# Layers 1 to 3 of a graph network: four one-hot slots, and window turns, dense adds and node tiles two or three quads later

### What is the reference?

```python
def _mean_aggregate(x, src, dst, n_nodes):
    msg = x[src]
    summed = jax.ops.segment_sum(msg, dst, num_segments=n_nodes)
    deg = jax.ops.segment_sum(jnp.ones((src.shape[0],), x.dtype), dst, num_segments=n_nodes)
    return summed / jnp.maximum(deg, 1.0)[:, None]

def _sage_conv(x, src, dst, Wl, bl, Wr, n_nodes):
    return _mean_aggregate(x, src, dst, n_nodes) @ Wl.T + bl + x @ Wr.T

h = jax.nn.relu(_sage_conv(x, src, dst, W1l, b1l, W1r, n))
h = jax.nn.relu(_sage_conv(h, src, dst, W2l, b2l, W2r, n))
out = _sage_conv(h, src, dst, W2l, b2l, W2r, n)
x = _layernorm(x + out)
```

### Which lines change?

The relation table's room (128 partitions of it) is used in layers 1 to 3 for four one-hot slots where there were two. A window is turned three slots after its last quad and not one. A dense run is added one slot later, and the four runs start 0, 2, 4 and 6 slots later, with their units closer together. Node tiles start at least two slots apart and not one; their own rows are loaded five slots ahead and not three, into three buffers and not two, and are turned three slots ahead and not one. Layer 0 keeps its order.

```diff
-        rel_pairs = sb("rel_pairs", [RP, RK, 2, RW], F32R, pass0)
+        rel_pairs_all = sb("rel_pairs", [P, RK, 2, RW], F32R, pass0)
+        rel_pairs = rel_pairs_all[0:RP, :, :, :]
...
-            unit_slot = [3 + u * (groups - 3 - EARLY) // units for u in range(units)]
+            unit_slot = [3 + u * (groups - 3 - EARLY - 2 * (WD - 1)) // units + 2 * (u // NB) for u in range(units)]
...
-            TURN = 2 if first else 1
+            TURN = 2 if first else 3
+            HOTS = 2 if first else 4
...
-            ready = [max(last_quad(last_window[b]) + TURN + 1 if last_window[b] >= 0 else 0, added_slot[last_dense[b]] + 1 if last_dense[b] >= 0 else 0) for b in range(NB)]
+            ready = [max(last_quad(last_window[b]) + TURN + 1 if last_window[b] >= 0 else 0, added_slot[last_dense[b]] + 2 if last_dense[b] >= 0 else 0) for b in range(NB)]
...
-                start.append(max([ready[b]] + ([start[j - 1] + (3 if first else 1)] if j else []) +
+                start.append(max([ready[b]] + ([start[j - 1] + (3 if first else 2)] if j else []) +
...
+            def z_at(slot):
+
+                return [j for j in range(NB) if max(0, start[j] - 3) == slot]
...
-                    hot = sb(f"fhot{k}", [P, 2, GC, WIDE], F32, tmp)
+                    hot = (rel_pairs_all[:, :, :, :].rearrange("p k a f -> p (k a f)")[:, 0:HOTS * GC * WIDE]
+                           .rearrange("p (r c w) -> p r c w", r=HOTS, c=GC))
...
-                    HB = 2
+                    HB = 3
...
-                                    if max(0, start[j] - 3) == s:
+                                    if max(0, start[j] - 5) == s:
                                         load_h(j)
...
-                            for w in turned_at(slot + 1):
+                            for w in [w for w in range(windows) if last_quad(w) + first == slot]:
...
-                                for j in at(s, -1):
+                                for j in z_at(s):
                                     act.wait_ge(s_hT, j + 1)
...
-                            if g >= 2:
-                                dve.wait_ge(s_seg, g - 1)
-                            dve.tensor_tensor(hot[:, g % 2, :, :],
+                            if g >= HOTS:
+                                dve.wait_ge(s_seg, g - HOTS + 1)
+                            dve.tensor_tensor(hot[:, g % HOTS, :, :],
...
-                            window_hots(0)
+                            for g in range(min(HOTS - 1, groups)):
+                                window_hots(g)
...
-                                if s + 1 < groups:
-                                    window_hots(s + 1)
+                                if s + HOTS - 1 < groups:
+                                    window_hots(s + HOTS - 1)
...
-                                if s in added_slot:
-                                    add_dense(added_slot.index(s))
+                                if s - 1 in added_slot:
+                                    add_dense(added_slot.index(s - 1))
...
-                                last = pe.matmul(seg_bank[w % 2][:, 0:sum_cols], hot[:, g % 2, c, :],
+                                last = pe.matmul(seg_bank[w % 2][:, 0:sum_cols], hot[:, g % HOTS, c, :].bitcast(F32),
...
-                                for j in at(s, -1):
+                                for j in z_at(s):
                                     z_turn(j)
```

### What does the profiler show before the change?

How to read it: one execution, slowest core, us unless ns; L and a number is a source line. 1 busy time by engine, 2 the same in 40 slices (tenths; PEclk the granted TensorE clock), 3 DMA queues, 4 the chain that set the end, 5 groups by cost and what they waited for, 6 DMA issues and landing times. The chain is left out here.

```text
span 3891.2 us, 51950 instructions
## 1 busy us (share of the span) xinstructions
PE 3184.7 (82%) x17101; PEld 2455.1 (63%) x17101; DVE 1928.7 (50%) x4709; ACT 820.8 (21%) x1761; POOL 2796.0 (72%) x2819
## 2 busy tenths in 40 slices
PE   5599989989899985888888857878887678888886
PEld 4588878878888873555655545656555555565654
DVE  7788888888888873322222223322222343232324
ACT  1144444444444431200000011100000111000000
POOL 3277777777777755777777757777777577777775
PEclk6599999999999997999999989999999899999998
DMA  3355656556566544544555446545454465555553
GB/s 120 100 149 155 167 157 165 162 162 164 165 162 168 157 135 141 175 147 148 153 154 152 137 133 184 154 141 160 145 153 141 129 188 161 155 159 156 167 151 110
DMA packets 327112, 591.86 MB, mean 152 GB/s; under 512 B 62187, under 2 KB 234362, under 8 KB 326842
## 3 DMA queue, kind: packets, MB, share of 16 engines
q0 software_dynamic: 132192, 362.95, 33.7%
q1 hardware_dynamic: 191133, 223.06, 18.2%
q10 hardware_dynamic: 3517, 2.48, 0.2%
HBM read 531.72 MB, written 56.54 MB: 151 GB/s over the span
## 5 line engine op out<-in xcount | busy, mean ns | idle before, releaser
L1358 POOL DMA_INDIRECT frows<-table_h,src_idx x1776 | 1782.0, 1003 | 638.2 <-issue 529.3
L1827 PE MATMUL bank<-frows,fhot 128*128 128x256 f32 x3552 | 929.8, 408 | 434.6 <-DMA frows<-table_h,src_idx 433.3
L1827 PEld LDWEIGHTS bank<-frows,fhot 128*128 128x128 f32 x3552 | 689.1, 202 | 619.9 <-issue 514.9
L1358 POOL DMA_INDIRECT rows_arena<-table_scaled_x,src_idx x782 | 772.2, 987 | 301.2 <-issue 297.2
L1580 DVE TENSOR_TENSOR fhot<-iota_w,dst_local 128x512 f32<-128x512 f32 x444 | 305.9, 690 | 1026.0 <-PE bank L1827 1019.7
L1867 PE MATMUL bank<-fcounts,rows_arena 128*128 128x456 bf16 x3528 | 762.8, 362 | 15.7 <-DVEq L1671 15.7
L1808 PE MATMUL bank<-rel_pairs,ftype_hot 125*128 125x258 f32 x4688 | 662.4, 296 | 40.2 <-ACT ftype_hot L1485 40.2
L1808 PEld LDWEIGHTS bank<-rel_pairs,ftype_hot 125*128 125x128 f32 x4688 | 611.1, 196 | 52.4 <-issue 40.7
L1867 PEld LDWEIGHTS bank<-fcounts,rows_arena 128*128 128x128 bf16 x3528 | 351.5, 100 | 349.9 <-issue 43.6
L1827 PE MATMUL bank<-rows_arena 128*128 128x258 f32 x1564 | 373.3, 380 | 0.1
L1827 PEld LDWEIGHTS bank<-rows_arena 128*128 128x128 f32 x1564 | 283.5, 190 | 34.2 <-DVE rows_arena L1580 0.3
(11 more groups left out here) (173 smaller groups left out, 2573.8 us busy)
## 6 DMA issues: line engine op xcount, KB each, us to landing
fcounts<-edge_counts SPq DMA_DIRECT2D x144, 456.0 KB, 4.1
rows_arena<-in_edge_type_dram SPq DMA_DIRECT2D x195, 187.5 KB
frows<-table_h,src_idx POOLq DMA_INDIRECT x1776, 2.8
rows_arena<-table_h SPq DMA_DIRECT2D x48, 384.0 KB, 3.6
type_idx<-table_h SPq DMA_DIRECT2D x144, 128.0 KB, 4.0
rows_arena<-table_scaled_x,src_idx POOLq DMA_INDIRECT x782
table_h<-work SPq DMA_DIRECT2D x96, 128.0 KB, 3.9
edge_counts<-fcount SPq DMA_DIRECT2D x12, 950.0 KB, 4.3
```

The costliest lines, as they stand in the source:

```text
L1358: pool.indirect_dma_start(out=rows[:, g % ring, c, :], out_offset=None, in_=table[:, :], in_offset=bass.IndirectOffsetOnAxis(ap=src_idx[:, ...
L1827: last = pe.matmul(seg_bank[w % 2][:, 0:sum_cols], hot[:, g % 2, c, :], data[:, c, 0:sum_cols], start=(g % GW == 0 and c == 0), stop=(g == ...
```

### How long did it take before?

| | |
|---|---|
| time, median of 3 (lowest to highest) | 3895.8 us (3889.38 to 3896.07) |
| the profiled execution, its time / its span | 3893.61 us / 3891.2 us |
| PE, DVE, ACT, POOL busy | 82%, 50%, 21%, 72% |
| gathers of layers 1 to 3 (L1358) | 1776, from 1483.7 to 3856.1 us |
| duration of one, lowest / median / highest | 941 / 946 / 2065 ns |
| its landing, lowest / median / highest | 2.7 / 2.8 / 6.2 us |
| mean granted TensorE clock | 0.929 of full speed |

### What was expected?

GpSimd's gathers were taken to bound layers 1 to 3, with nothing from the steady part and 8 us from node tiles at layer ends: 3896 + 8 = 3904 us. It predicted 3903 us, 8 times in 10 between 3885 and 3918 us.

### Did it help?

Run time went up by 0.54%.

The changed kernel took 3914.8 us in the median of 10 runs (3906.67 to 3928.01), the kernel before 3894.64 us beside it (10 runs, 3889.38 to 3903.43). The ratio is 1.0054, with a 95% interval of 1.004 to 1.0068: slower by about 20 us.

The account below looks back on a forecast made before the run.

Parts of the forecast that it names:

- slower as the likeliest side: Whole kernel: slower by over 0.2%, chance 0.52; within 0.2%, chance 0.26; faster by over 0.2%, chance 0.22.
- Gathers set the pace, and freeing TensorE gains nothing: Layers 1 to 3: gathers and their issue take 2311 of 2372 us; TensorE's waits lie off the path.
- Tiles at 3.2 us, 16 us at most, of which I took 8: Layer ends: 2, 2 and 1 more node tiles after the last quad, 5 x 3.2 = 16 us at most, taken as 8.
- The discount: Layer ends: 16 us at most taken as 8, for first tiles overlapping the last window's turn and shorter tiles without norm.
- Nothing from the steady part: While gathers run in layers 1 to 3: the ring of four quads never fills, so no gain expected.
- The strongest way to the other side: Gathers in layers 1 to 3: one-hots and adds stop bunching, mean falls 15 ns, 27 us go, ending at 3877 us.

### Why was the prediction right, and where its sum was not?

The prediction was +8 us, 3903 us in a range of 3885 to 3918 us, with slower as the likeliest side; measured were +20 us, 3914.8 us. The direction and the main mechanism were right. The size was less than half of the measured one, and it was the width of the range, up to 3918 us, that held the outcome.

**What costs the time.** The main cause is the end of each layer. Between the last gather of a layer and the next layer's first, node tiles go one after another through TensorE and VectorE, 3.2 us apart. The change's schedule puts 6, 6 and 6 of them behind the last sums of layers 1, 2 and 3, where there were 4, 4 and 5. From the last gather to the next layer's first, or to the end, it was 25.8, 27.1 and 35.1 us and is 32.5, 32.7 and 38.2 us: 15.4 of the 29.0 us by which the two profiled executions differ. With the long subtractions out of both kernels the ends still differ by 14.4 us.

**Gathers set the pace, and freeing TensorE gains nothing: right.** GpSimd waited for TensorE for 11.0 us in all before and 6.7 us after, while TensorE waited for gathered rows 433.3 and 441.0 us. The idle time between the gathers of a layer summed to 540.3 us in both. With the four one-hot slots alone the kernel took 3892.01 us against 3890.34 us (ratio 1.0001, 0.9987 to 1.0015): their wait, for the sums of the same quad, had not moved.

**Tiles at 3.2 us, 16 us at most, of which I took 8: the term that was mis-sized.** The discount was for first tiles that run while the last window is copied and turned, and for shorter tiles without the norm. The tiles without the norm are not shorter, 3.2 us apart as well (2264.84, 2268.05, 2271.25 and 2274.46 us before). And the overlap with the window's turn saves nothing: in layer 1 the first product starts 1.0 us sooner behind the last sums than before, and the second 0.8 us later behind the first (3.94 us and not 3.13). The full 16 us was the right figure for the whole change, 15.4 us measured. That it came out so closely is in part luck: where only the node tiles were spaced or only the turns and dense runs were later, layers 1 and 2 had one tile more than before, and their ends grew by 2.1 to 6.9 us, not by 3.2.

**Nothing from the steady part: wrong by the other half.** The gathers themselves grew from 1782.0 to 1793.0 us, all of it in the first quarter of each layer, where VectorE splits the node rows by subtractions of 0.95 us. A gather that starts under such a subtraction, or under a one-hot, is held up until that has ended. The gathers held up under subtractions cost 15.3 us before and 25.3 us after, those under one-hots 82.6 and 83.1 us. The change packs the dense units closer, and by the schedule's formula that halves the slots between two splits. With the subtractions cut to 8 of 256 columns the kernel before fell to 3874.42 us (ratio 0.9944, 0.9929 to 0.9959), and the difference of the first quarters between before and after from 11.5 to 3.3 us. That they hold gathers up is shown. Why more gathers are held up in the change isn't settled: the node tiles spaced and loaded earlier, alone, leave the splitting in its slots and have nearly the same growth of the first quarters, 10.3 us, and with the subtractions short the gathers of the two kernels still differ by 8.1 us, under the one-hots. The growth came in each of the five profiles that had a later turn or spaced tiles (7.7 to 10.9 us over the gathers of the three layers, each against the kernel before with the same subtractions), and not with the four one-hot slots alone (2.4 us less).

**The strongest way to the other side, gathers shorter by 15 ns in the mean since VectorE's work no longer bunches against them: the right place, the wrong sign.** The mean went from 1003 to 1010 ns, 11 us. The prediction priced this only as a gain. A term whose sign the rows don't give belongs in the range on both sides.

**The parts don't add.** With the later turns and dense runs alone the kernel took 3916.57 us (ratio 1.0061), with the node tiles' part alone (starts two slots apart, own rows loaded and turned earlier) 3907.42 us (1.004), against 1.0054 for the whole. Each makes the ends longer in its own way. With the later turns alone layer 3's last tiles waited 2.78 and 3.44 us for their loads, which the change's earlier loads take away. With the node tiles' part alone the last sums of layer 1 began 6.96 us behind the last gather and not 3.42: the rows of the quad before last came 2.7 us later than before, for a reason that isn't known, and TensorE did its sums at 1.2 GHz, in 3.75 us and not 1.97.

### What carries over to other kernels?

Where an in-order stream such as the gathers sets the pace, slack given to the engines behind it is worth nothing while the stream runs, and what is moved later by a slot is paid for when the stream ends: count the units that stand behind its last item and multiply by their spacing, without a discount that no row shows. Put the start of the last item's work beside it: in the partial changes here it moved the end as much as a tile did. Look at formulas that derive one part of the schedule from another; here the spacing of the splits followed from that of the dense units. And where GpSimd issues gathers, VectorE's work between two SBUF tensors has a price on the gathers' path even when VectorE is half idle.

### What did the runs show of the hardware?

A gather that starts while VectorE runs a one-hot or a subtraction, both of which have two inputs in SBUF, ends 0.82 us after that operation, whatever its own start. In the kernel before 274 of the 1776 gathers took over 1.0 us, 101.9 us over the usual 0.946 us in all. 279 started with more than 0.2 us of a one-hot or a subtraction to go, and 261 of those were long; the other 18 had started within 0.05 us of that operation's own start. After, it was 285 long ones with 112.9 us. Of 124 gathers before, and 110 after, that started under a VectorE operation that reads one input from PSUM (an add to the sums, a take) none was long. In the other direction hardly anything is held up: the 253 one-hots before that started while a gather ran took 0.69 us in the median, as the others did, and 0.72 us at most. The longest are five that started within 0.02 us behind a gather's start; all of them ended 0.72 us behind that start, so the gather held them up for some 0.03 us at most.

The Trainium skill, SBUF — State Buffer, section "SBUF: two separate sides", has a rule that bears on this: VectorE and GpSimd share a pair of ports as a lock, whichever starts first holds it for its whole instruction, and a VectorE operation with two SBUF inputs takes part in that only against a GpSimd operation that reads SBUF. The traces agree for the gathers that start second: they are held up until VectorE's operation is over. A gather, on the other hand, lets go long before its 0.95 us are over. The same section puts the stall of a DMA issued from GpSimd, whose descriptors can't be written, down to VectorE's faster modes, and reports a probe in which `tensor_tensor` didn't stall such a DMA. Here it did: the one-hot and the subtractions are `tensor_tensor` operations, on two float32 tensors and on one of float32 and one of bf16. The gathers take their row numbers from `src_idx` in SBUF, so they may count as readers of it; no run here tests that.

TensorE's granted clock was 0.50, the lower of its two levels (1.2 GHz), in a stretch of 3.7 us that followed a wait of 5.24 us for gathered rows, and eight matmuls took 3.75 us there against 1.97 us. The length of the wait alone doesn't tell when this happens: in layer 1 of the change eight matmuls took 3.63 us at 0.50 behind a wait of 2.80 us, and in the kernel before 1.97 us at the full clock behind a wait of 2.65 us.
